# Moving row gathers and index look-ups between two stages of a graph network, and adding rows on TensorE in a shared loop

## The chip, the cores and the metric

The kernel runs on one core of one Trainium2 chip. The metric is the device time of one execution in microseconds (us). The engines that matter here are TensorE (PE), VectorE (DVE), ScalarE (ACT), GpSimd (POOL), which issues all gathers and scatters by index, and SyncE (SP), which issues the plain transfers. About 0.3% of the time, some 19 us, is what a measurement of this kernel can tell from no change.

## The reference, cut to what matters

50000 nodes with 256 features each and 25000 edges, sorted by destination, run through four graph layers one after the other:

1. sage: the mean of the source rows of a node's edges, `relu([x, mean] @ W + b)`, divided by its norm, added to x, then layer norm.
2. attention over the edges: `h = x @ W.T`, edge weights from a softmax over each destination, sum, residual, layer norm.
3. two graph convolutions with layer norms, relu and residuals, a projection, layer norm.
4. two graph attention layers with four heads and self loops, elu after each, residual, layer norm.

For the change three lines of it are seen again below: `x[src]` (source rows by index), `elu(h)` = max(h, 0) + min(exp(h), 1) - 1, and `layernorm(x3 + elu(h2))` at the end of the last layer.

## The kernel before, in words

Nodes are put into 396 tiles of 128 rows. The first 198 tiles (the lo half) hold the nodes that receive edges, and, in slots left free, "holes": nodes without edges that fill these slots. The other 198 tiles (the hi half) hold only nodes without edges. Each half is worked in 99 pairs of tiles; a pair is the unit of every loop. Nodes without edges need no sum over edges, so the hi half runs ahead and beside the lo half wherever an engine has room. A loop is written as stages with lags, in half steps of a pair (`in_turn`): a stage (lag, kind, f) works on the pair that entered lag half steps ago; kind 0 is the lo half and kind 1 the hi half. Each engine works through its own list in order, and waits on counting semaphores. Loops of PE, DVE, ACT and SP are hardware loops over nine pairs; POOL's lists are written out in full.

What sets the order of the work around the change:

- `node_order` (from L623). DVE and PE build two histograms. From the first come `order` (which node stands in which hi slot) and the list of holes in DRAM (`holes`); from the second the list `code`, which says for each node where it stands. POOL then runs one list: 99 gathers `hole(t)` (L679), each of which fetches one column of 128 node numbers for the lo tiles (`nodelo`); then 99 rounds of two gathers of 128 input rows for a hi pair (`sage.gather`, L989, tile `xs`) and one hole; then 198 scatters that write the place of the lo nodes into `code` (L692); two gathers `lastpos` (L696); and 198 gathers `srcpos` (L700), which look up for every edge where its source node stands. `srcpos` is needed from the layer after sage on. Meanwhile PE, ACT, DVE and SP run the sage layer of the hi half (`HiSage`, table `t_x`; its rows come from POOL's gathers, nine pairs of buffers) and after it both convolutions' hi part (`HiConvolutions`, tiles `xs`, `zhi`, `yhi`, `t`), which needs nothing of POOL.
- `sage_phase` (from L1703), the sage layer of the lo half. POOL gathers per pair two tiles of source rows (`rows<-in_x_dram,src`) and two of the nodes' own rows (`xlo<-in_x_dram,nodelo`), nine pairs ahead at most.
- Each phase ends with all its transfers landed and a barrier of all engines.
- `first_gat_phase` (from L2701). The lo half runs the first attention layer of four heads (with the matmuls for the second), and in the same loop the hi half runs the end of the last one (`HiLastGat`, L1612): elu, residual with x3, layer norm, scatter of the rows to the output. On DVE the hi part is two passes over 128 x 512 values: L1668 computes min(exp, 1) + max(h, 0), L1673 subtracts 1 and adds x3; then the statistics. PE had no part in it. The last phase, `last_gat_phase`, does the same end for the lo half in another way: PE adds x3 and max(h, 0) into a PSUM bank `base` by matmuls with the identity matrix (L2943, L2944), and DVE makes one pass, min(exp, 1) + base (L3007). The constant -1 is left out there, since a layer norm follows that takes the mean away.

Of the kernel before, what the change touches and what calls it, by code (L numbers as in the profile page):

```python
# [9 lines left out]
ALU = mybir.AluOpType  # L10
# [5 lines left out]
N = 50000  # L16
# [9 lines left out]
GT = 2  # L26
ETILES = 198
# [4 lines left out]
PAIRS = ETILES // GT  # L32
# [12 lines left out]
BANK = 512  # L45
CHUNK = 9
NCHUNK = ETILES // CHUNK


def build(nc, a, out):  # L50
# [569 lines left out]
                link(last_)  # L620


def node_order(nc, a, g):  # L623

    LEAD = 99
    PARTS, PERBANK = 3, 50
    with Phase(nc) as ph:
        RING = 6
# [6 lines left out]
        hole, rank, cum, tot = (ph.sb(n, [P, ETILES]) for n in ("hole", "rank", "cum", "tot"))  # L635
# [4 lines left out]
        place, natural, hist, sofar, total, orders, hirank, code = (  # L640
            ph.sb(n, [P, NQ]) for n in ("place", "natural", "hist", "sofar", "total", "orders", "hirank", "codes"))
# [16 lines left out]
        with nc.Block() as block:  # L658
# [11 lines left out]
            @block.gpsimd  # L670
            def _(pool):
                pool.iota(iotaq[:], [[1, NQ]], base=0, channel_multiplier=0, allow_small_or_imprecise_dtypes=True).then_inc(bases, 1)
                pool.iota(natural[:], [[P, NQ]], base=0, channel_multiplier=1, allow_small_or_imprecise_dtypes=True).then_inc(bases, 1)
                pool.iota(lopos[:], [[1, ETILES]], base=0, channel_multiplier=NQ).then_inc(bases, 1)
                pool.wait_ge(ranked, 1)
                pool.wait_ge(written, 16)

                def hole(t):
                    pool.indirect_dma_start(g["nodelo"][:, t:t + 1], None, g["holes"],  # L679
                                            bass.IndirectOffsetOnAxis(rankx[:, t:t + 1], 0), bounds_check=LO - 1,  # L680
                                            oob_is_err=False).then_inc(held, 16)
                for t in range(LEAD):
                    hole(t)
                pool.wait_ge(asked, 3)
                for m in range(PAIRS):
                    sage.gather(pool, m)
                    hole(LEAD + m)
                pool.wait_ge(held, ETILES * 16)
                pool.wait_ge(traced, 16)
                pool.wait_ge(bases, 3)  # L690
                for t in range(ETILES):
                    pool.indirect_dma_start(g["code"], bass.IndirectOffsetOnAxis(g["nodelo"][:, t:t + 1], 0), lopos[:, t:t + 1], None,  # L692
                                            bounds_check=N - 1, oob_is_err=False).then_inc(scattered, 16)
                pool.wait_ge(scattered, ETILES * 16)
                for h in range(2):
                    pool.indirect_dma_start(g["lastpos"][:, h:h + 1], None, g["code"],  # L696
                                            bass.IndirectOffsetOnAxis(g["lastnode"][:, h:h + 1], 0), bounds_check=N - 1,
                                            oob_is_err=False).then_inc(srced, 16)
                for t in range(ETILES):
                    pool.indirect_dma_start(g["srcpos"][:, t:t + 1], None, g["code"],  # L700
                                            bass.IndirectOffsetOnAxis(g["src"][:, t:t + 1], 0), bounds_check=N - 1,
                                            oob_is_err=False).then_inc(srced, 16)
                pool.wait_ge(srced, (ETILES + 2) * 16)

            @block.tensor
            def _(pe):
# [192 lines left out]
def need(eng, sem, turn, back=0):  # L899

    n = turn.count(1, 1 - back)
    if isinstance(n, int) and n <= 0:
        return
    if not isinstance(n, int):
        assert PEEL * HALF + turn.off + 1 - back >= 1
    eng.wait_ge(sem, n)


def landed(eng, sems, turn, size):

    ring = len(sems)
    eng.wait_ge(sems[turn.slot(ring)], turn.turns(ring, size))
# [73 lines left out]
def gathers(pool, out, table, idx, m, sem):  # L986

    for j in range(GT):
        pool.indirect_dma_start(out[:, j, :], None, table, bass.IndirectOffsetOnAxis(idx[:, m * GT + j:m * GT + j + 1], 0),  # L989
                                bounds_check=table.shape[0] - 1, oob_is_err=False).then_inc(sem, 16)  # L990


def tiled(table, wide):

    return table.rearrange("(p t) c -> p t c", t=wide)
# [616 lines left out]
class HiLastGat:  # L1612


    def __init__(self, ph, g):
        R, RG = 3, 9
        self.g, self.R, self.RG = g, R, RG
        row = [P, GT, D]
        self.passed = ph.sem("passed_hi")
        self.p, self.ex, self.above, self.x3 = ([ph.sb(f"{k}{s}", row) for s in range(R)] for k in ("phi", "exhi", "abovehi", "x3hi"))  # L1620
        self.y, self.o = ([ph.sb(f"{k}{s}", row) for s in range(RG)] for k in ("yhi", "ohi"))
        self.stat = Batches(ph, "hi")
        self.loaded, self.in_x3 = ph.ring("in_p", R), ph.ring("in_x3", R)
        self.scattered = ph.ring("scattered", RG)
        self.exped, self.lifted, self.added, self.made = (ph.sem(n + "_hi") for n in ("exped", "lifted", "added", "made"))
        self.ps, self.x3s = tiled(g["p2"], NQ), tiled(g["x3"], NQ)

    def scatter(self, pool, m):
# [8 lines left out]
    def on_sync(self, sp):  # L1637
        def loads(t):
            need(sp, self.exped, t, back=self.R)
            load(sp, self.ps, self.p, self.loaded, t, ETILES)  # L1640
            need(sp, self.added, t, back=self.R)
            load(sp, self.x3s, self.x3, self.in_x3, t, ETILES)
        return [(0, 1, loads)]

    def on_scalar(self, act):
        def elus(t):
            s = t.slot(self.R)
            landed(act, self.loaded, t, 16)
            need(act, self.added, t, back=self.R)
            act.activation(self.ex[s][:], self.p[s][:], ACT.Exp)  # L1650
            act.activation(self.above[s][:], self.p[s][:], ACT.Relu).then_inc(self.exped, 1)

        def stds(t):
            self.stat.roots(act, t, self.g["eps"][:])

        def outs(t):
            need(act, self.stat.weighed, t)
            freed(act, self.scattered, t, 16 * GT)
            self.stat.scaled(act, self.o[t.slot(self.RG)], self.y[t.slot(self.RG)], t).then_inc(self.made, 1)
        return [(12, 1, outs), (5, 1, stds), (2, 1, elus)]  # L1660

    def on_vector(self, dve, steps):
        R, stat = self.R, self.stat

        def ys(t):
            s, r = t.slot(R), t.slot(self.RG)
            need(dve, self.exped, t)
            dve.scalar_tensor_tensor(self.ex[s][:], self.ex[s][:], 1.0, self.above[s][:], ALU.min, ALU.add).then_inc(self.lifted, 1)  # L1668
            yield
            need(dve, self.lifted, t)  # L1670
            landed(dve, self.in_x3, t, 16)
            need(dve, self.made, t, back=self.RG)
            dve.scalar_tensor_tensor(self.y[r][:], self.ex[s][:], -1.0, self.x3[s][:], ALU.add, ALU.add).then_inc(self.added, 1)  # L1673
            yield
            need(dve, self.added, t)
            last = yield from moments(dve, steps, self.passed, self.y[r], stat.st[s], stat.mv[:, r, :, :])
            last.then_inc(stat.spread, 1)

        def weights(t):
            yield from stat.weights(dve, steps, t)  # L1680
        return [(7, 1, weights), (3, 1, ys)]

# [18 lines left out]
def sage_phase(nc, a, g):  # L1703


    RG, R = 9, 3
    x = a["x"]
    with Phase(nc) as ph:
# [14 lines left out]
        (hotted, summed, turned_a, carry_done, turned, copied, product, rectified, squared, normed, added, made, marked) = (  # L1723
            ph.sem(n) for n in ("hotted", "summed", "turned_a", "carry_done", "turned", "copied", "product", "rectified", "squared",
                                "normed", "added", "made", "marked"))
        x1s, marks = tiled(g["x1"], NQ), tiled(g["marks"], NQ)
        with nc.Block() as block:
            @block.gpsimd
            def _(pool):
                pool.wait_ge(zeroed, 1)  # L1730
                for m in range(PAIRS):
                    s = m % RG
                    if m >= RG:
                        pool.wait_ge(summed, m - RG + 1)
                    gathers(pool, rows[s], x, g["src"], m, got_rows[s])
                    if m >= RG:
                        pool.wait_ge(added, m - RG + 1)
                    gathers(pool, xlo[s], x, g["nodelo"], m, got_x[s])

            @block.sync  # L1740
            def _(sp):
# [959 lines left out]
def first_gat_phase(nc, g):  # L2701
# [3 lines left out]
    with Phase(nc) as ph:  # L2705
# [30 lines left out]
        with nc.Block() as block:  # L2736
# [29 lines left out]
            def _(pe):  # L2766
# [16 lines left out]
                def products(t):  # L2783
# [4 lines left out]
                        for c in range(2):  # L2788
                            last = pe.matmul(po[:, j, 0:CW], vT[t.slot(R)][:, c, j, :], g["g2w"][:, c, :], start=False, stop=(c == 1))  # L2789
                    last.then_inc(product, 1)  # L2790
                in_turn(pe, [(6, 0, transposes), (8, 0, products), (1, 0, sums)])

            @block.scalar
            def _(act):
# [248 lines left out]
```

## Time and profile before

| what | us |
|---|---|
| median of 3 runs (6177.63 to 6192.43) | 6188.65 |
| profiled execution, its own time | 6192.48 |
| its span, first to last instruction | 6190.8 |
| node_order from the first hole to the last look-up | 268 to 1412 |
| lo half of sage, first gather to last store | 1431 to 2035 |
| the shared loop of the first attention layer, about | 4621 to 5255 |

The profile is of one execution; the times of its rows are microseconds from the span's start. An engine's busy time counts its instructions and not its waits. A gather or scatter of POOL has a row for the time in which POOL prepares its descriptors; the transfer follows. A float32 matmul has two records, and records overlap, so the cost of a group of matmuls in a row is read from start to start.

### The profile page before, as it was taken

How to read it: one execution, taken by the hardware profiler on the slowest of the kernel's cores; microseconds unless marked ns; L12 is line 12 of the kernel's file. 1: busy time of each engine (PE TensorE's matmuls, PEld its weight loads, DVE VectorE, ACT ScalarE, POOL GpSimd, SP SyncE). 2: the span in 40 equal slices, each digit the busy share in tenths (PEclk: the TensorE clock that was granted, in tenths of full speed). 3: DMA queues.
4: the chain of work that ended last, by engine and by line, in shares of the span. 5: the costliest groups of instructions: out<-in, count | busy, mean ns of one | idle time of the engine just before them, and what ended most of it. 6: DMA issues, size and time to landing. Idle time of an engine off the chain costs nothing. (4 is left out here: it accounts for less than half of the span.)

```text
span 6190.8 us, 108855 instructions
## 1 busy us (share of the span) xinstructions
PE 4553.6 (74%) x23950; PEld 3633.1 (59%) x23950; DVE 4729.3 (76%) x16303; ACT 3154.2 (51%) x6743; POOL 3394.6 (55%) x3190
## 2 busy tenths in 40 slices
PE   1528769977999699697777799996958888005776
PEld 1214447865777588576666688885745555004665
DVE  6927767866888688797988788887569998208887
ACT  0008866754666355255444455553738888003555
POOL 0277777776775660264433322223747775764776
PEclk6869989988999899799999899998979999557887
DMA  3005679633443677376666566665848887204665
GB/s 67 1 11 193 197 148 161 177 125 103 142 142 116 202 245 241 124 250 207 197 186 192 186 211 208 207 204 156 224 132 251 252 252 218 59 3 130 190 192 160
DMA packets 695304, 1030.99 MB, mean 167 GB/s; under 512 B 233289, under 2 KB 293147, under 8 KB 694974
## 3 DMA queue, kind: packets, MB, share of 16 engines
q1 hardware_dynamic: 561662, 766.68, 40.4%
q0 software_dynamic: 133312, 261.08, 15.8%
q14 instruction: 266, 2.18, 0.1%
q8 instruction: 64, 1.05, 0.1%
HBM read 608.15 MB, written 420.58 MB: 166 GB/s over the span
## 5 line engine op out<-in xcount | busy, mean ns | idle before, releaser
L989 POOL DMA_INDIRECT rows<-t_p,srcpos x396 | 436.2, 1102 | 256.4 <-POOLq L140 136.2
L989 POOL DMA_INDIRECT rows<-t_z,srcpos x198 | 200.9, 1015 | 542.9 <-PE pa L2542 437.0
L1957 POOL DMA_INDIRECT got<-t_scores,srcpos x396 | 420.7, 1062 | 127.5 <-issue 127.5
L989 POOL DMA_INDIRECT rows<-t_x,srcpos x198 | 197.8, 999 | 376.3 <-POOLq L140 276.3
L989 POOL DMA_INDIRECT rows<-t_xz,srcpos x198 | 199.8, 1009 | 337.5 <-PE pa L2382 257.9
L679 POOL DMA_INDIRECT nodelo<-t_holes,rankx x198 | 249.9, 1262 | 189.8 <-DMA t_holes<-holesT 129.8
L1032 DVE SCALAR_TENSOR_TENSOR aT<-aT,wside 128x2 f32<-128x2 f32 x1584 | 275.5, 216 | 45.4 <-ACT aT L1792 9.7
L1631 POOL DMA_INDIRECT out_dram<-ohi,order x198 | 217.3, 1098 | 144.0 <-ACT ohi L1608 92.9
L974 PE MATMUL bank<-ident,xs 128*128 128x128 f32 x792 | 127.1, 284 | 214.3 <-DMA xs<-in_x_dram,order 176.5
L982 PE MATMUL po<-w6T,aT 128*128 128x256 f32 x792 | 206.8, 406 | 77.2 <-DVE aT L1032 77.1
L2902 POOL DMA_INDIRECT out_dram<-o,nodelo x198 | 214.8, 1085 | 82.5 <-issue 52.0
L989 POOL DMA_INDIRECT rows<-in_x_dram,src x198 | 213.5, 1078 | 78.9 <-issue 58.5
L2789 PE MATMUL po<-g2w,vT 128*128 128x264 f32 x792 | 256.4, 451 | 0.0
L2943 PE MATMUL base<-x,ident 128*128 128x256 f32 x396 | 157.2, 485 | 130.5 <-ACT above L2955 127.4
L700 POOL DMA_INDIRECT srcpos<-t_code,src x198 | 217.6, 1099 | 63.2 <-issue 63.2
L692 POOL DMA_INDIRECT t_code<-lopos,nodelo x198 | 209.2, 1057 | 71.5 <-issue 68.8
L974 PEld LDWEIGHTS bank<-ident,xs 128*128 128x128 f32 x792 | 92.6, 143 | 264.4 <-DMA xs<-in_x_dram,order 204.4
L989 POOL DMA_INDIRECT xlo<-in_x_dram,nodelo x198 | 204.2, 1031 | 73.8 <-issue 61.1
L1122 ACT ACTIVATE xTs<-bank 128x512 f32<-128x512 f32 x99 | 56.9, 575 | 362.5 <-PE bank L974 362.5
L1957 POOL DMA_INDIRECT got<-t_marks,srcpos x198 | 201.9, 1020 | 64.2 <-issue 64.2
L989 POOL DMA_INDIRECT xs<-in_x_dram,order x198 | 198.8, 1004 | 60.4 <-issue 57.3
L1780 PE MATMUL po<-w,xT 128*128 128x256 f32 x792 | 229.0, 412 | 0.0
(592 smaller groups left out, 16518.0 us busy)
## 6 DMA issues: line engine op xcount, KB each, us to landing
t_x<-x SPq DMA_DIRECT2D x198, 256.0 KB
t_p<-p SPq DMA_DIRECT2D x198, 256.0 KB
phi<-t_p SPq DMA_DIRECT2D x198, 256.0 KB, 3.3
plo<-t_p SPq DMA_DIRECT2D x198, 256.0 KB
t_x<-x1s SPq DMA_DIRECT2D x99, 256.0 KB
t_xz<-x1s SPq DMA_DIRECT2D x99, 256.0 KB
xs<-t_x SPq DMA_DIRECT2D x99, 256.0 KB
t_z<-zhi SPq DMA_DIRECT2D x99, 256.0 KB
```

The costliest lines, as they stand in the source:

```text
L679: pool.indirect_dma_start(g["nodelo"][:, t:t + 1], None, g["holes"], bass.IndirectOffsetOnAxis(rankx[:, t:t + 1], 0), bounds_check=LO - 1, ...
L692: pool.indirect_dma_start(g["code"], bass.IndirectOffsetOnAxis(g["nodelo"][:, t:t + 1], 0), lopos[:, t:t + 1], None, bounds_check=N - 1, o ...
L700: pool.indirect_dma_start(g["srcpos"][:, t:t + 1], None, g["code"], bass.IndirectOffsetOnAxis(g["src"][:, t:t + 1], 0), bounds_check=N - 1 ...
L974: last = pe.transpose(bank[:, c, j, :], x[:, j, c * P:(c + 1) * P], ident[:])
L982: ins = pe.matmul(bank[:, j, 0:hi - lo], xT[:, c, j, :], w[:, c, lo:hi], start=first and c == 0, stop=(c == 1))
L989: pool.indirect_dma_start(out[:, j, :], None, table, bass.IndirectOffsetOnAxis(idx[:, m * GT + j:m * GT + j + 1], 0), bounds_check=table.s ...
L1032: last = dve.scalar_tensor_tensor(aT[:, :, j, c:c + 1], p[:, :, c:c + 1], w[:, turn.tile(j), side], aT[:, :, j, c:c + 1], ALU.mult, ALU.add)
L1631: pool.indirect_dma_start(self.g["out"], bass.IndirectOffsetOnAxis(self.g["order"][:, ETILES + m * GT + j:ETILES + m * GT + j + 1], 0), se ...
L1780: last = pe.matmul(po[:, j, :], part[s][:, c, j, :], g["w0"][:, 2 * k + c, :], start=False, stop=(k == 1 and c == 1))
L1957: pool.indirect_dma_start(got[:, t, :], None, src, bass.IndirectOffsetOnAxis(g["srcpos"][:, t:t + 1], 0), bounds_check=P * NQ - 1, oob_is_ ...
L2789: last = pe.matmul(po[:, j, 0:CW], vT[t.slot(R)][:, c, j, :], g["g2w"][:, c, :], start=False, stop=(c == 1))
L2902: pool.indirect_dma_start(g["out"], bass.IndirectOffsetOnAxis(g["nodelo"][:, m * GT + j:m * GT + j + 1], 0), o[m % RG][:, j, :], None, bou ...
```

## The change

Three parts:

1. In `node_order` POOL's first run of holes is cut from 99 to 16; then follow the 99 rounds of two row gathers and one hole as before, and then the 83 holes that are left.
2. Of the 198 look-ups `srcpos`, 60 stay at the end of `node_order`; 138 move into POOL's list of `sage_phase`, one or two of them after each pair's four gathers.
3. In the shared loop of `first_gat_phase` PE adds x3 and max(h, 0) of the hi pair into three new PSUM banks `basehi` (two matmuls for each of the two tiles), DVE's two passes become one, which reads `base` from PSUM, and the stages behind it move back by one half step.

```diff
+EARLY = 60
+def source_place(pool, g, t, sem):
+    pool.indirect_dma_start(g["srcpos"][:, t:t + 1], None, g["code"], bass.IndirectOffsetOnAxis(g["src"][:, t:t + 1], 0),
+                            bounds_check=N - 1, oob_is_err=False).then_inc(sem, 16)
 def node_order(nc, a, g):
-    LEAD = 99
+    LEAD = 16
...
                 for m in range(PAIRS):
                     sage.gather(pool, m)
                     hole(LEAD + m)
+                for t in range(LEAD + PAIRS, ETILES):
+                    hole(t)
...
-                for t in range(ETILES):
-                    pool.indirect_dma_start(g["srcpos"][:, t:t + 1], None, g["code"], ...
-                pool.wait_ge(srced, (ETILES + 2) * 16)
+                for t in range(EARLY):
+                    source_place(pool, g, t, srced)
+                pool.wait_ge(srced, (EARLY + 2) * 16)
...
 class HiLastGat:
+        self.base = [ph.ps(f"basehi{s}", row) for s in range(R)]
...
-            need(sp, self.added, t, back=self.R)
+            need(sp, self.laid, t, back=self.R)
             load(sp, self.x3s, self.x3, self.in_x3, t, ETILES)
...
+    def on_tensor(self, pe):
+        ident = self.g["ident"]
+        def bases(t):
+            s = t.slot(self.R)
+            need(pe, self.exped, t)
+            landed(pe, self.in_x3, t, 16)
+            need(pe, self.added, t, back=self.R)
+            for j in range(GT):
+                pe.matmul(self.base[s][:, j, :], ident[:], self.x3[s][:, j, :], start=True, stop=False)
+                last = pe.matmul(self.base[s][:, j, :], ident[:], self.above[s][:, j, :], start=False, stop=True)
+            last.then_inc(self.laid, 1)
+        return [(3, 1, bases)]
...
-        return [(12, 1, outs), (5, 1, stds), (2, 1, elus)]
+        return [(13, 1, outs), (6, 1, stds), (2, 1, elus)]
...
-            need(dve, self.exped, t)
-            dve.scalar_tensor_tensor(self.ex[s][:], self.ex[s][:], 1.0, self.above[s][:], ALU.min, ALU.add).then_inc(self.lifted, 1)
-            yield
-            need(dve, self.lifted, t)
-            landed(dve, self.in_x3, t, 16)
+            need(dve, self.laid, t)
             need(dve, self.made, t, back=self.RG)
-            dve.scalar_tensor_tensor(self.y[r][:], self.ex[s][:], -1.0, self.x3[s][:], ALU.add, ALU.add).then_inc(self.added, 1)
+            dve.scalar_tensor_tensor(self.y[r][:], self.ex[s][:], 1.0, self.base[s][:], ALU.min, ALU.add).then_inc(self.added, 1)
...
-        return [(7, 1, weights), (3, 1, ys)]
+        return [(8, 1, weights), (4, 1, ys)]
...
 def sage_phase(nc, a, g):
                     gathers(pool, xlo[s], x, g["nodelo"], m, got_x[s])
+                    for t in range(EARLY + m * (ETILES - EARLY) // PAIRS, EARLY + (m + 1) * (ETILES - EARLY) // PAIRS):
+                        source_place(pool, g, t, srced)
+                pool.wait_ge(srced, (ETILES - EARLY) * 16)
...
 def first_gat_phase(nc, g):
-                in_turn(pe, [(6, 0, transposes), (8, 0, products), (1, 0, sums)])
+                in_turn(pe, [(6, 0, transposes), (8, 0, products), (1, 0, sums)] + hi.on_tensor(pe))
```

## Rows read from the trace of the kernel before

**Rows 1.** The page's first line.

```profile
span 6190.8 us, 108855 instructions
```

**Rows 2.** Busy time in stretches: window, its length, PE, PEld, DVE, ACT, POOL, clock, DMA share, GB/s.

```profile
850.00:1118.00 268.00, 213.55 (x1128) 181.57 (x1128) 191.65 (x602) 165.59 (x334) 201.21 (x191) 0.93 0.94 148
1118.00:1352.00 234.00, 228.35 (x1248) 199.18 (x1248) 209.10 (x632) 183.46 (x369) 173.85 (x154) 1.00 0.52 175
...
1430.00:2037.00 607.00, 569.56 (x2970) 451.71 (x2970) 501.36 (x2478) 400.07 (x1089) 417.67 (x396) 0.97 0.44 131
...
4640.00:5240.00 600.00, 483.61 (x2098) 334.89 (x2099) 574.66 (x1500) 494.25 (x850) 416.79 (x369) 0.92 0.81 249
...
1000.00:1100.00 100.00, 92.55 (x500) 79.27 (x499) 81.67 (x249) 71.65 (x145) 77.27 (x72) 1.00 1.00 161
...
1200.00:1300.00 100.00, 100.00 (x555) 88.22 (x555) 90.97 (x278) 80.06 (x164) 76.69 (x68) 1.00 0.52 181
```

**Rows 3.** The same view of POOL alone, in other stretches.

```profile
340.00:441.00 101.00, 77.54 (x78) 0.53 0.02 3
441.00:838.00 397.00, 305.61 (x298) 0.98 0.58 188
...
1131.00:1352.00 221.00, 171.78 (x153) 1.00 0.50 175
...
1430.00:1830.00 400.00, 309.64 (x295) 0.97 0.48 140
```

**Rows 4.** PE's waits, 445 to 846 us: for whom, us in total, times, longest.

```profile
PE bank L974 <- DMA xs<-in_x_dram,order: 176.5, 97, 95.7
```

**Rows 5.** Timeline of POOL: start us, us, instruction, idle before it.

```profile
336.37 3.06 POOL L679 DMA_INDIRECT nodelo<-t_holes,rankx  x1 [0.30 <-issue]
...
839.84 1.22 POOL L692 DMA_INDIRECT t_code<-lopos,nodelo  x1 [2.68 <-DMA nodelo<-t_holes,rankx]
...
1410.87 1.00 POOL L700 DMA_INDIRECT srcpos<-t_code,src  x1 [0.31 <-issue]
```

**Rows 6.** Timeline: ends and beginnings of stages, all engines.

```profile
880.09 1.11 PE L974 MATMUL bank<-ident,xs 128*128 128x128 f32 x4 [34.09 <-DMA xs<-t_x]
...
1345.09 7.74 SPq L2180 DMA_DIRECT2D t_y<-t  x4
...
1422.75 0.07 DVE L1827 MEMSET sc<- 128x16 f32 x1 [70.27 <-PEq L140]
...
1430.73 1.00 POOL L989 DMA_INDIRECT rows<-in_x_dram,src  x1 [18.87 <-DVE rows L1831]
...
2021.47 0.26 PE L1777 MATMUL po<-b,ones 3*128 3x256 bf16 x1 [0.78 <-ACT relu L1803]
...
2034.91 0.33 SPq L2180 DMA_DIRECT2D t_marks<-sc  x1
```

**Rows 7.** Timeline of PE in the sage layer, one group of two successive pairs.

```profile
1705.60 1.05 PE L1763 MATMUL pa<-hot,rows 128*128 128x128 f32 x8
...
1711.19 1.05 PE L1763 MATMUL pa<-hot,rows 128*128 128x128 f32 x8
```

**Rows 8.** Groups of instructions, 4700 to 5200 us: busy, mean ns, idle before them.

```profile
L1668 DVE SCALAR_TENSOR_TENSOR exhi<-exhi,abovehi 128x512 f32<-128x512 f32 x80 | 53.8, 672 | 2.8 <-ACT abovehi L1651 2.8
```

**Rows 9.** Timeline of PE in the shared loop, start us, us.

```profile
4917.24 0.63 PE L974 MATMUL pv<-ident,v 128*128 128x128 f32 x4
4917.80 0.28 PE L2787 MATMUL po<-b,ones 3*128 3x264 bf16 x1
...
4920.31 0.59 PE L2773 MATMUL pg<-rows,hot 128*128 128x256 f32 x2
```

**Rows 10.** Timeline of PE in the last loop, sums, then the matmuls into base.

```profile
5900.07 0.59 PE L2932 MATMUL pg<-rows,hot 128*128 128x256 f32 x2
...
5901.30 0.68 PE L2943 MATMUL base<-x,ident 128*128 128x256 f32 x2
...
5902.25 0.59 PE L2943 MATMUL base<-x,ident 128*128 128x256 f32 x2
```

More of the change, by code:

```diff
@@ L698, in _ @@
                                             oob_is_err=False).then_inc(srced, 16)
-                for t in range(ETILES):
-                    pool.indirect_dma_start(g["srcpos"][:, t:t + 1], None, g["code"],
-                                            bass.IndirectOffsetOnAxis(g["src"][:, t:t + 1], 0), bounds_check=N - 1,
-                                            oob_is_err=False).then_inc(srced, 16)
-                pool.wait_ge(srced, (ETILES + 2) * 16)
+                for t in range(EARLY):
+                    source_place(pool, g, t, srced)
+                pool.wait_ge(srced, (EARLY + 2) * 16)
             @block.tensor
@@ L1624, in __init__ @@
         self.scattered = ph.ring("scattered", RG)
-        self.exped, self.lifted, self.added, self.made = (ph.sem(n + "_hi") for n in ("exped", "lifted", "added", "made"))
+        self.exped, self.laid, self.added, self.made = (ph.sem(n + "_hi") for n in ("exped", "laid", "added", "made"))
+        self.base = [ph.ps(f"basehi{s}", row) for s in range(R)]
         self.ps, self.x3s = tiled(g["p2"], NQ), tiled(g["x3"], NQ)
@@ L1725, in sage_phase @@
                                 "normed", "added", "made", "marked"))
+        srced = ph.sem("srced")
         x1s, marks = tiled(g["x1"], NQ), tiled(g["marks"], NQ)
```

## The prediction

> **What bounds the kernel now.** I read the busy time by stretches first, then the timelines around the three places, then the waits. The kernel is a row of stages with barriers between them, so each stage has its own bound, and the gains and losses of stages add up. The span is 6190.8 us and the profiled execution's own time 6192.48, so 1.7 us lie around it [rows 1].
>
> *Node order, 268 to 1412 us: POOL's list.* In its quiet stretch POOL issues 78 gathers in 101 us, 1.30 us each; between hi gathers and holes 298 in 397 us, 1.33 each; beside the convolutions 153 in 221, 1.44 each [rows 3]. The hi sage loop waits for those gathers: PE spends 176.5 us on them, 95.7 before the first pair and some 81 inside the loop [rows 4]. The convolutions begin at 880 and their last store is issued at about 1352.8, but the next stage starts at 1422.75, because POOL looks up sources until 1411.9 [rows 5, 6]. So both ends of this stage hang on POOL.
>
> *Sage, lo half, 1431 to 2035 us: TensorE.* PE is busy 570 of 607 us at 0.97 of the clock, 2970 records or 30 per pair [rows 2]; a pair is 5.59 us when nothing stalls [rows 7] and (2034.9 - 1430.7) / 99 = 6.1 with fill and drain. POOL is saturated for the first 400 us as well, 295 gathers, 1.356 us each [rows 3], 5.4 us per pair: it leads by nine pairs, and only just.
>
> *Shared loop, 4621 to 5255 us: VectorE.* DVE is busy 575 of 600 us, PE 484, ACT 494 [rows 2]. 2098 PE records at 21.9 per pair are 96 pairs in 600 us, 6.25 us each.
>
> **Part 1 and 2 in node order: what goes.** The first 22 holes run at 3.37 us beside the second histogram (the row at 336.4 is one of them [rows 5]), until about 340; that stretch only changes from holes to 16 holes and six gathers. The 83 holes taken out of the front stood in the quiet stretch: 83 x 1.30 = 108 us. PE is free for the hi sage loop from about 350 (445.9 less 95.7 [rows 4]) and the first pair will have landed by then; four to five pairs will be issued, less than the nine buffers, so POOL isn't stopped. The loop stays POOL's at 3 x 1.33 us per pair, starts 95 us earlier and ends 108 us earlier, and so does the start of the convolutions: 772 for 880.
>
> The 83 holes come back behind the gathers. Partly beside the convolutions, they cost 1.33 to 1.44; at 1.38 they take 114 us, and the scatters start at about 846 instead of 839.8 [rows 3, 5]. This is hidden: POOL's scatters and what waits behind them take 291 us as before (839.8 to about 1131), so its 60 look-ups end at 1137 + 60 x 1.44 = 1224, and the convolutions end later. They have 47 pairs in 268 us beside the scatters (1128 records of 24, with the fill) and 52 in 234 us after them, 4.5 a pair; in full flow 500 records per 100 us beside scatters, with DMA at 1.00, and 555 after them, 23.1 pairs or 4.33 us each [rows 2]. Shifted, they spend 278 us instead of 238 beside scatters; at 10% slower that is 4 us, and I take 4.5. Their last store goes out at 1352.8 - 108 + 4.5 = 1249. It needs 3 us to land, and the 8.5 us that lie between the last look-up's landing and the next stage (1411.9 + 2.4 to 1422.75 [rows 5, 6]): the next stage starts at 1261 instead of 1422.75. **Gain 162 us**; bounds: 108 if the convolutions gave nothing more (they are late by the 54 us), 184 if POOL's 138 x 1.33 all counted.
>
> **Part 2 in sage: what is added.** POOL's list grows from 396 to 534 entries. Behind each look-up stand the next pair's gathers, and PE waits for them. A look-up has the price of a gather, since 1.30 to 1.44 covers all kinds [rows 3]. DVE's work is the same over a longer stage, so I take 1.346, between 1.30 (quiet) and 1.356 (here): 534 x 1.346 = 719 us. POOL is the bound: 5.39 entries or 7.26 us a pair, against 5.6 to 6.1 of PE. Now PE follows POOL by one pair. The last xlo gather is issued two look-ups before the end, lands 2.4 us later; then PE has transposes (0.6) and the two products of the last pairs, one of which waited behind them (4.3), and from the last product to the last store 13.4 us as now [rows 6], with a slower clock for an often idle PE some 1.5 more. 719 - 2.7 + 2.4 + 0.6 + 4.3 + 13.4 + 1.5 = 738.5, against 604.2. **Loss 134 us**; bounds: 534 x 1.30 gives 110, 534 x 1.40 gives 163.
>
> The page GPSIMD Engine Reference of the Trainium skill (section 8, key points) says that GpSimd and VectorE share SBUF interfaces and get in each other's way when VectorE reads two SBUF inputs or runs in a two-port mode. The trace agrees: 3.37 us beside the histogram, 1.30 in the quiet, 1.356 beside sage [rows 3, 5]. It speaks against moving look-ups from the quiet end of node order (the last ran at 1.31 [rows 5]) to sage, and the 1.346 pays for that.
>
> **Part 3, the shared loop.** DVE loses one pass of 0.67 us [rows 8] and keeps one at much the same price; with its hand-over that is 6.25 - 0.6 = 5.6 us per pair. PE gets four matmuls of 128x256 float32; in the last loop a tile of them takes 0.95 us from start to start, 1.90 a pair [rows 10]. The other PE groups of a pair without stalls: sums 1.23 (5900.07 to 5901.30 [rows 10]), transposes 0.56, products 2.51 [rows 9]. Together 6.2 us. The bound changes from DVE at 6.25 to PE at 6.2. How near PE gets to its sum: the convolutions ran at 4.33, their floor; sage needed 6.1 against 5.59 [rows 6, 7], 9% more, of which fill and drain are a good part. I take 1.5%: 6.29, **loss 4 us**; bounds: 6.2 x 99 gives -5, 6.2 x 1.04 = 6.45 gives +20. The new wait of DVE for `laid` costs nothing as long as PE's bases stand one half step earlier: DVE has 0.6 us of slack a pair. ACT (494 of 600) gets its outs in the half step in which it had less to do. x3's buffers come free earlier, at PE instead of DVE.
>
> Sum: -162 + 134 + 4 = -24 us; 6192.5 - 24 = 6168.5 for a profiled execution; the profiled one lay 3.8 above the median, so 6188.65 - 24 = 6165 us.
>
> **The rivals.**
>
> *A, the forecast*, 6165 (own range 6145 to 6187), chance 0.58.
>
> *B, scatters hold the convolutions.* They already ran at 20.8 pairs per 100 us with DMA at 1.00 of its time, 23.1 at 0.52 [rows 2]. If beside scatters they run 10% slower still for 278 us, the stage ends 28 us later: 6193. For: DMA is nearly full. Against: before, the same scatters ran beside the same loop. Chance 0.20.
>
> *C, slower: TensorE's clock in the shared loop.* This loop's granted clock is 0.92, between its levels of 2.4 and 1.2 GHz [rows 2]; it is lower after PE has waited (four transposes take 1.11 us after 34 us of idling [rows 6], 0.63 in this loop [rows 9]); today DVE's bound hides it. If PE becomes the bound and the clock goes on dipping to the mean of about 0.88, a pair takes 6.2 / 0.88 = 7.0 us, 99 x 0.79 = 78 more than now instead of 4: 6239. It decides from 0.92 on: 6.74 gives +49 and 6210. Against: a PE that is the bound hardly waits, and in the convolutions it had 1.00 [rows 2]. Chance 0.09.
>
> *D, DVE's relief counts.* PE's sum may overlap better than I read it: then 5.6 a pair, -64 us, 6097. Chance 0.10. The page Perfetto Trace Analysis of the Trainium skill (section Identifying the Most-Contended Engine) judges TensorE by weight-load busy share, not by matmul share. That share is 56% here [rows 2], which speaks for room and for 6097; I go by starts, which gave 6.2.
>
> *E, the moved look-ups don't delay sage* (POOL only fills waits): 6031. Against: POOL is saturated for 400 us. Chance 0.03.
>
> **Numbers.** The likeliest is A, 6165. 0.3% is 18.6 us: faster is below 6170. A gives 0.36 faster and 0.22 same, B 0.02 and 0.17 and 0.01 slower, C 0.01 same and 0.08 slower, D 0.10 and E 0.03 faster: faster 0.51, same 0.40, slower 0.09. The range 6130 to 6203 holds A and B and leaves most of C, D and E out.
>
> **What would show it.** In the changed profile: hi sage's first transposes at 350, convolutions from about 772; the next stage's memsets near 1261; POOL with 1.34 to 1.36 us per entry throughout sage, PE waiting on `rows` there, the stage some 740 us long; in the shared loop PE busy over 95% at a clock near 1.0, DVE below 92%, a pair 6.2 to 6.4 us. Wrong would be: PE's clock in the shared loop below 0.95; convolutions longer than 480 us; sage's entries above 1.40 us or POOL waiting for buffers.

## The result, and the profile after

The changed kernel takes 6176.79 us (median of 12 runs, 6165.82 to 6188.75) against 6190.41 us for the kernel before, a ratio of 0.9981 with an interval of 0.9972 to 0.999: some 12 us faster, where 24 were forecast. The small difference is what is left of large ones, two of which I had sized wrongly in opposite directions. The first line of the profile page:

```profile
span 6174.1 us, 110422 instructions
```

It was 6190.8 [rows 1], so the profiled executions differ by 16.7 us. POOL's timeline shows where. Its columns are the start, the duration, the instruction and, in brackets, the idle time before it. These are the first gather of lo sage, the first of the next stage and the first of the shared loop:

```profile
1245.49 0.99 POOL L997 DMA_INDIRECT rows<-in_x_dram,src  x1 [15.93 <-DVE rows L1854]
...
1985.13 1.02 POOL L1980 DMA_INDIRECT got<-t_marks,srcpos  x1 [0.31 <-issue]
...
4564.97 1.00 POOL L997 DMA_INDIRECT rows<-t_p,srcpos  x1 [67.36 <-POOLq L142]
```

The same three in the kernel before:

```profile
1430.73 1.00 POOL L989 DMA_INDIRECT rows<-in_x_dram,src  x1 [18.87 <-DVE rows L1831]
...
2041.05 1.01 POOL L1957 DMA_INDIRECT got<-t_marks,srcpos  x1 [0.30 <-issue]
...
4621.43 1.00 POOL L989 DMA_INDIRECT rows<-t_p,srcpos  x1 [69.77 <-POOLq L140]
```

The shared loop ends with the last scatter of `ohi` on this timeline, at 5271.2 us before and 5258.5 after. The reader subtracts column by column:

| stretch | before | after | difference | forecast |
|---|---|---|---|---|
| node order, up to lo sage's first gather | 1430.7 | 1245.5 | -185.2 | -162 |
| lo sage, up to the next stage's first `got` | 610.3 | 739.6 | +129.3 | +134 |
| the stages between | 2580.4 | 2579.9 | -0.5 | 0 |
| shared loop, first gather to last `ohi` scatter | 649.8 | 693.5 | +43.7 | +4 |
| what follows | 919.6 | 915.6 | -4.0 | 0 |

The busy time by windows of the changed kernel (columns as in [rows 2]): the convolutions beside the scatters, all of lo sage, the middle of the shared loop, and 80 us of its start:

```profile
846.00:1132.00 286.00, 272.31 (x1480) 236.10 (x1479) 243.60 (x743) 214.23 (x433) 218.07 (x198) 1.00 0.98 169
...
1245.00:1985.00 740.00, 603.73 (x2970) 457.84 (x2970) 504.67 (x2476) 404.15 (x1089) 554.36 (x536) 0.96 0.36 108
4640.00:5240.00 600.00, 560.56 (x2637) 436.21 (x2636) 482.74 (x1285) 463.80 (x794) 366.86 (x335) 0.94 0.77 227
4640.00:4720.00 80.00, 80.00 (x399) 63.38 (x398) 72.59 (x195) 70.40 (x123) 59.26 (x54) 1.00 0.88 266
```

The last two rows are the riddle of this case. In its first 18 pairs the shared loop does what part 3 was meant to do: TensorE is busy for 80 of 80 us at 1.00 of its clock, and ScalarE's activations recur every 18.08 us for three pairs, 6.03 us a pair. Over the whole loop TensorE is busy for 93%, its clock is 0.94, VectorE has fallen from 575 to 483 of 600 us [rows 2], and the loop is longer than before.

The waits after 4700 us (for whom, us in total, times, the longest), VectorE's first, then TensorE's:

```profile
DVE yhi L1692 <- PE basehi L1664: 41.1, 63, 3.8
DVE rows L2848 <- issue: 34.3, 8, 4.8
DVE ag L2857 <- issue: 15.7, 8, 2.4
...
PE pg L2796 <- DVE ag L2862: 39.4, 8, 5.9
```

Eight times VectorE stands still for 3.5 to 4.8 us with "issue" as the reason, which means that it waited for nothing that this view shows. Eight times TensorE waits for it. The stage has 11 turns of nine pairs; two are written out ahead of the loop, and nine turns in a loop have eight jumps back. The gaps lie some 63 us apart, one turn. One of them on VectorE's timeline:

```profile
4915.75 0.25 DVE L1015 BATCH_NORM_AGGREGATE mv_hi<-st_hi 128x2 f32<-128x6 f32 x2 [0.15 <-DVE st_hi L1009]
4920.76 0.75 DVE L2848 TENSOR_TENSOR rows<-rows,alpha 128x512 f32<-128x512 f32 x1 [4.76 <-issue]
4921.43 0.47 DVE L2850 TENSOR_SCALAR hot<-iota,slot 128x128 f32<-128x128 f32 x2
4923.80 0.48 DVE L2857 SCALAR_TENSOR_TENSOR ag<-ag,wlane,pg 128x256 f32<-128x256 f32 x1 [1.90 <-issue]
```

and what TensorE makes of it:

```profile
4917.75 0.59 PE L1663 MATMUL basehi<-x3hi,ident 128*128 128x256 f32 x2
...
4925.02 1.19 PE L2796 MATMUL pg<-rows,hot 128*128 128x256 f32 x2 [5.38 <-DVE ag L2862]
...
4927.57 1.09 PE L982 MATMUL pv<-ident,v 128*128 128x128 f32 x4
...
4933.23 1.00 PE L1663 MATMUL basehi<-x3hi,ident 128*128 128x256 f32 x2
```

TensorE idles 5.38 us and then comes back at the lower level of its clock: from the sums to the first base it needs 8.21 us (4925.02 to 4933.23), with transposes of 1.09 us instead of 0.63. A few microseconds earlier, in the same loop, that stretch takes 4.30 (4913.45 to 4917.75). The granted clock of 4925.0 to 4933.5 us is 0.50. So a jump costs some 5 us of waiting and some 4 of slow clock. A turn with a jump takes 62.98 us (4737.35 to 5178.19 on TensorE's timeline, seven turns); nine pairs at 6.03 are 54.24; the difference is 8.7, and eight of them are 70 us.

Two more views tell what stands in the gap. The first is of the line at which the loop is written (L953): COMPARE_BRANCH is VectorE's jump and FUSED_REGOPS the first instruction behind it, each with the start of its first and of its last one.

```profile
L953 DVEq COMPARE_BRANCH  x8: 63/63/63, 4728.7 to 5169.3; - x8
L953 DVEq FUSED_REGOPS  x8: 62/63/63, 4732.7 to 5173.2; - x8
```

The first lies 4.0 us behind its jump and the last 3.9. In the kernel before, the same two lines of the same loop (L945) are 0.3 to 0.4 us apart:

```profile
L945 DVEq COMPARE_BRANCH  x8: 56/56/63, 4791.5 to 5186.2; - x8
L945 DVEq FUSED_REGOPS  x8: 62/63/63, 4791.9 to 5186.6; - x8
```

The second is the transfer queue over which the engines get their instructions (packets, MB, share), over 440 us of the loop, 4740 to 5180 us in the changed kernel and then 4800 to 5240 in the one before:

```profile
q14 instruction: 39, 0.32, 0.2%
...
q14 instruction: 4, 0.03, 0.0%
```

So the changed kernel fetches instructions again in every turn, and the kernel before doesn't.

**Theory J**, as I had it before the runs: VectorE's jump back leaves it without instructions for 4 us and more. While VectorE is the bound, its work is queued up and covers this; once it is no longer the bound, it waits for TensorE's bases in every pair, has nothing queued when the jump comes, and the gap is open. The theory has two halves, that the jump makes the gap, and that queued work decides whether it costs anything. The runs bear out the first and, as will be seen, not the second. **Rival C**, mine from the prediction: TensorE is the bound and its clock dips; four matmuls more a pair are too much.

### The profile page after: what moved, and what is told of

The parts are those of the page before. It is cut to its first block and busy times, and to the rows that moved or that the text cites. A ratio compares the mean times of both kernels' runs of the same rounds, so it can differ in the third digit from the quotient of the medians.

```text
span 6174.1 us, 110422 instructions
## 1 busy us (share of the span) xinstructions
PE 4701.7 (76%) x24742; PEld 3775.2 (61%) x24742; DVE 4678.6 (76%) x16204; ACT 3160.4 (51%) x6743; POOL 3381.2 (55%) x3190
## 5 line engine op out<-in xcount | busy, mean ns | idle before, releaser
L2812 PE MATMUL po<-g2w,vT 128*128 128x264 f32 x792 | 243.4, 432 | 0.0
L1119 PE MATMUL bank<-w,xTs 128*128 128x256 f32 x792 | 224.2, 405 | 0.0
L1009 DVE BATCH_NORM_STATS2 st_lo<-y 128x6 f32<-128x256 f32 x594 | 221.4, 414 | 3.5
L990 PE MATMUL po<-w1T,aT 128*128 128x256 f32 x792 | 199.0, 394 | 30.6 <-DVE aT L1040 30.1
```

The costliest lines, as they stand in the source:

```text
L990: ins = pe.matmul(bank[:, j, 0:hi - lo], xT[:, c, j, :], w[:, c, lo:hi], start=first and c == 0, stop=(c == 1))
L1009: last = dve.bn_stats(st[:, j, :], y[:, j, :])
L1119: last = pe.matmul(self.po[s][:, j, :], self.xT[s][:, c, j, :], g["w0"][:, c, :], start=False, stop=(c == 1))
```

## Experiments

**Which part costs.** The first run leaves the shared loop as it was, the second changes only it.

```
# no_third: the changed kernel, HiLastGat as before, and
-  in_turn(pe, [(6, 0, transposes), (8, 0, products), (1, 0, sums)] + hi.on_tensor(pe))
+  in_turn(pe, [(6, 0, transposes), (8, 0, products), (1, 0, sums)])
# third_alone: the kernel before, with HiLastGat and this line of the changed one
```

> The changed kernel with the shared head loop as it was before (parts 1 and 2 alone). In the profile of the changed kernel the first gather of that loop is issued 56 us earlier than before (4565.0 for 4621.4) and its last scatter only 13 us earlier, so both theories put some 43 us of loss into the loop. Expected if stages add up: -56 us against before, about 6134, the loop 650 us long and 6.25 us a pair. If instead the earlier stages gave less than the one profile says, and the loop's loss is an accident of that execution, it is nearer to 6177.

Measured: 6142.06 us, ratio 0.9922 (0.9908 to 0.9936), -48 us. The loop takes 649.1 us.

> The kernel before with the shared head loop of the changed one alone (part 3). Expected: +40 to +45 us, about 6232, eight gaps of DVE of 4 to 5 us, one per turn of its loop of nine pairs, each followed by TensorE at the lower level of its clock. My own step of the prediction would give +4, 6194. If parts 1 and 2 are what disturbs the loop (POOL's places, the DMA queues), part 3 alone costs much less than 40.

Measured: 6235.88 us, ratio 1.0073 (1.0061 to 1.0085), +45 us. The loop takes 692.5 us, as in the changed kernel. In the loop part 3 costs the same with the others (44 us) and without them (43), so it isn't disturbed by them. By the whole kernels it is 35 and 45 us; in the profiled executions the difference lies ahead of the loop, most of it in node order (lo sage's first gather at 1253.7 us in no_third, 1245.5 in the changed kernel), which part 3 doesn't touch. Without part 3 the change would have been four times as good.

**The jump.** VectorE's program of this one loop is written out for all 11 turns; the other engines keep their loops.

```
 def in_turn(eng, stages, steps=None, links=(0, 0), rounds=0, flat=False):
-    for k in range(PEEL):
+    for k in range(NIT if flat else PEEL):
         for r in range(SL):
             step(k, r)
+    if flat:
+        for r in range(last):
+            step(NIT + r // SL, r % SL)
+        return
...
-  in_turn(dve, [...] + hi.on_vector(dve, steps), steps, links=(2, 1), rounds=3)
+  in_turn(dve, [...] + hi.on_vector(dve, steps), steps, links=(2, 1), rounds=3, flat=True)
```

> The changed kernel with VectorE's program of the shared head loop written out for all its turns, so that VectorE doesn't jump back in it; the other engines keep their loops, and what is computed stays the same. Theory J (the jump back, once in nine pairs, leaves VectorE without instructions for 4 us and more now that it has no backlog of them; TensorE waits for it and then runs for some 9 us at the lower clock): all eight gaps go, the loop runs at the 6.03 us a pair of its first 18 pairs, 8 x 8.8 = 70 us less, 6107. Rival C (TensorE is the bound of the loop and its clock dips for other reasons, the bases are simply too much): no change, 6177, clock still about 0.93.

Measured: 6117.64 us, ratio 0.988 (0.9865 to 0.9895), 59 us below the changed kernel. The loop takes 623.6 us (4575.8 to 5199.4), 69.9 less than the 693.5, which is the 8 x 8.7 of theory J; node order gave 6 us less in this profiled execution than in that of the changed kernel (first lo gather at 1251.6), and the rest of the shortfall is spread likewise over the stages ahead. Its window:

```profile
4640.00:5180.00 540.00, 540.00 (x2688) 427.16 (x2687) 479.94 (x1311) 472.35 (x807) 398.31 (x343) 1.00 0.86 257
```

TensorE is busy 540 of 540 us at 1.00 of the clock. It has the same matmuls as in the changed kernel, so rival C falls: the clock didn't dip by itself, it dipped after the eight waits.

**More work for VectorE.** If VectorE's queue covers the jump, giving VectorE a needless pass must make the changed kernel faster.

```
             need(dve, self.laid, t)
+            dve.scalar_tensor_tensor(self.ex[s][:], self.ex[s][:], 1.0, self.ex[s][:], ALU.min, ALU.min).then_inc(self.lifted, 1)
+            yield
+            need(dve, self.lifted, t)
             need(dve, self.made, t, back=self.RG)
```

> The changed kernel with a pass of VectorE more in the hi half of the shared head loop (min(ex, 1) on 128x512 in place, which changes nothing in the output), some 0.6 us a pair; TensorE keeps the bases. Theory J: VectorE is the bound again at about 6.25 us a pair, its jumps are hidden again, TensorE is not left waiting; the loop takes 650 us instead of 693, so that more work makes the kernel faster: 6134. Rival C: VectorE's pass can only add to a loop that TensorE bounds: 6177 to 6200. A third view, that the gaps stay whoever is the bound: 6.25 x 99 + 8 x 8 = 6200 and more.

Measured: 6150.92 us, ratio 0.9939 (0.9925 to 0.9953), 26 us below the changed kernel although it does more. The loop takes 657.2 us, 7 more than expected; I haven't taken those apart. VectorE's waits after 4700 us, all that are listed:

```profile
DVE mv_hi L1015 <- DVE st_hi L1009: 11.9, 78, 0.2
DVE rows L2852 <- issue: 4.4, 8, 0.6
```

One every 57.8 us, the pauses at the jumps are 0.6 us at most instead of 4.8. That looks like the cover, but it isn't. The two lines of the jump and the instruction queue (4745 to 5185 us) in this run:

```profile
L953 DVEq COMPARE_BRANCH  x8: 56/56/63, 4741.4 to 5145.9; - x8
L953 DVEq FUSED_REGOPS  x8: 62/63/63, 4741.7 to 5146.3; - x8
...
q14 instruction: 4, 0.03, 0.0%
```

VectorE takes up its next instruction 0.3 to 0.4 us after the jump, not 4.0, and there are 4 packets of instructions for 39: no fetch was left that anything could cover. The pass made VectorE busier, and it also made its program longer, and this run can't tell by which of the two the fetches ended.

**The jump in the kernel before.** The same writing out, where VectorE is the bound (the diff is that of flat_dve, on the kernel before).

> The kernel before, with VectorE's program of the shared head loop written out for all its turns. In the trace of before, VectorE has no gap of over 1.2 us in this loop at all. Theory J (the jump costs VectorE nothing while its work is queued up, which is so while it is the bound): no change, within 5 us of 6190, a pair 6.25 us. Rival K (a jump always costs VectorE some 4 us and more, and the writing out helps whoever is the bound): 8 x 4 to 8 x 8 us less, 6130 to 6160.

Measured: 6192.76 us, ratio 1.0003 (0.9994 to 1.0013). Nothing, so rival K falls: the jump is free there. The rows above say why: in that kernel the jump took 0.3 to 0.4 us and no instructions were fetched for it.

**Fewer jumps.** VectorE's loop gets a body of 18 pairs.

```
+    first = PEEL + (NIT - PEEL) % 2 if double else PEEL
+        with eng.Fori(0, (NIT - first) // 2) as j:
+            ...
+            for half in range(2):
+                for r in range(SL):
+                    step(j * 2 + (first + half), r)
```

> The changed kernel, in which VectorE's loop of the shared head loop has a body of 18 pairs instead of nine: it jumps back three times instead of eight. Theory J, with the price that the changed kernel shows (a turn of nine pairs takes 63 us with a jump and 54.2 without, 8.8 us): the loop takes 693.5 - 5 x 8.8 = 650 us, the kernel 6177 - 44 = 6133. If the gaps belong to the turns of TensorE's, ScalarE's or SyncE's loops, which stay as they are: eight gaps and 6177.

Measured: 6120.01 us, ratio 0.9883 (0.9868 to 0.9898). Three gaps, at 4833, 4950 and 5064 us, and a loop of 643.8 us (4556.6 to 5200.4): 20.2 over the one without jumps, 6.7 for each. The count of gaps follows VectorE's jumps and nobody else's, since the other engines still jump eight times. The price was lower than the 8.8 expected: the second gap of 1.3 to 2.4 us at `ag` is missing in these three, and TensorE waits 2.4 to 3.1 us instead of 3.7 to 5.9. Why the second gap depends on the body I haven't settled. The time is 13 us better than expected, 6 of it from the loop.

**The other loops.** The trace of before shows such gaps in three more stages. In the first GCN stage (3000 to 3400 us), VectorE's waits and TensorE's:

```profile
DVE own L2430 <- issue: 27.4, 7, 4.4
DVE add L2438 <- issue: 7.4, 7, 1.1
...
PE pa L2381 <- DVE hot L2431: 30.1, 18, 4.4
```

In the second GCN stage (3600 to 4160 us) VectorE has them too, and TensorE has no wait for VectorE of over 1.3 us:

```profile
DVE sc L2695 <- issue: 23.4, 15, 3.2
...
PE po L982 <- DVE z L2678: 8.9, 7, 1.3
```

> The changed kernel with VectorE's programs of all the staged loops written out, not only that of the shared head loop. In the trace of before, three other loops show VectorE's gap once in nine pairs: lo sage (3.4 to 3.9 us), the first GCN stage (3.3 to 4.4 us, then 1.1) and the second (2.9 to 3.2 us). Theory J with the cover read from the waits: in the first GCN stage TensorE waits 3.5 to 4.4 us each time, and 8 such waits with the slower clock behind them give 35 to 60 us; in the second TensorE is busy throughout and nothing comes of it; in sage POOL is the bound now and nothing comes of it either. So 6117 - 45 = 6072. Rival (each gap is given back by slack elsewhere, as in the second GCN stage): 6117, as with the shared loop alone.

The edit is `flat=True` on every `in_turn(dve, ...)`. Measured: 6032.31 us, ratio 0.9746 (0.9733 to 0.9759), 85 us below flat_dve where 45 were expected. By the starts of POOL's gathers, against the changed kernel: from the first GCN's first gather to the second's 516.2 instead of 562.2 us, -46, as the waits say; the second with what follows it 764.3 instead of 779.0, -15, where I had put nothing; lo sage 735.7 instead of 739.6. TensorE and VectorE in the first GCN:

```profile
PE po L994 <- DVE aT L1044: 53.8, 71, 1.0
...
PE pa L2408 <- DVE hot L2458: 0.5, 2, 0.3
```

The 30.1 us of TensorE's waits for `hot` are 0.5 now. In the second GCN stage the gap was not wholly hidden: the 8.9 us of short waits for `z` stood right there in the row, and I had read past them because none was long. Over the whole stage TensorE waits ten times for `z` before, 13.2 us, and three times, 4.3 us, with the loops written out, which is 9 of the 15 us. Against flat_dve the profiled execution is 88 us shorter, and 66 of them lie in these two; the rest is 12 us in node order and 6 each in lo sage and in the stages up to the first GCN, and I haven't separated what the written-out loops gave of it and what differs between executions anyway.

> All of VectorE's staged loops written out, with parts 1 and 2 and without part 3: VectorE keeps both passes of the shared head loop. Theory J: without jumps part 3 is worth what the bounds say, VectorE at 6.25 us a pair against TensorE at 6.03, and the traces of the loop, 649 against 624 us: this kernel is 25 us slower than the one with part 3, 6057. Rival (part 3 brings nothing, TensorE's and VectorE's bounds are the same within the measurement): 6032.

Measured: 6056.26 us, ratio 0.9782 (0.9769 to 0.9795), 24 us slower than with part 3. With the jumps gone, part 3 is worth 24 us; with them it cost 44 in its loop.

> As the kernel with all of VectorE's staged loops written out (6032), and those of TensorE, ScalarE and SyncE as well. In its trace TensorE and ScalarE show no gap of over 1.5 us that nothing explains. Theory J: where an engine's jump leaves no gap on the path there is nothing to gain, 6032 within 6. Rival (each engine's jump costs something that the records don't show as a gap): 10 to 40 us less.

Measured: 6030.98 us, ratio 0.9741 (0.9728 to 0.9754): the same as with VectorE's loops alone. The edit makes `flat=True` the default. The jumps of TensorE, ScalarE and SyncE cost nothing here.

**Parts 1 and 2 apart.**

```
# first_alone: the kernel before with
-    LEAD = 99
+    LEAD = 16
+                for t in range(LEAD + PAIRS, ETILES):
+                    hole(t)
# second_alone: no_third with LEAD = 99 again
```

> The kernel before with part 1 alone: 16 holes ahead of the hi gathers instead of 99, the rest behind them; all 198 look-ups of sources stay in node order. Theory P (POOL's list is full from 322 us to the end of node order, and only its length sets that end): the convolutions start and end over 100 us earlier and POOL's look-ups still end where they did, so no change, 6190 within 5. My prediction's reading of part 1 as 108 us off the front would, taken alone, give 6082.

Measured: 6190.93 us, ratio 1.0 (0.9991 to 1.0009). The last hi gather ends 108 us earlier, and POOL's last look-up ends at 1413.4 instead of 1411.9.

> The kernel before with part 2 alone: 99 holes ahead of the hi gathers, 60 look-ups in node order and 138 between the gathers of the lo sage loop. Theory P: node order now ends with the convolutions, whose last store is issued at 1353 and which the next stage follows by some 11 us, 1364 for 1423, so -59; sage +129 as in the changed kernel; together +70, 6260. With part 1 alone at nothing the two parts would then give -50 only together. Rival (the parts simply add): what part 1 alone gives and this one sum up to -50.

Measured: 6239.52 us, ratio 1.008 (1.0066 to 1.0093), +51 us; node order ended 78 us earlier instead of 59, since the convolutions gave their last store 11 us earlier in this execution than before, and the next stage's memsets stand 3 us behind it, not 11: the longer distance of before belonged to POOL's last look-up. Part 1 alone is 0, part 2 alone +51, both -48. They aren't worth anything by themselves: part 1 makes room at the end of TensorE's work, part 2 empties POOL's list so that the stage can end there.

**How many look-ups to move.**

> As the kernel with all of VectorE's staged loops written out (6032), with 140 instead of 60 look-ups in node order and 58 instead of 138 in lo sage. Theory P (POOL's list bounds both stages end to end, and a look-up costs 1.30 us here and 1.33 there): +104 us in node order, -107 in sage, 6029. Rival (TensorE's 5.6 to 6.1 us a pair are the bound of sage before POOL's 454 entries are: 6.1 x 99 = 604 us, only 105 less; or beside fewer look-ups sage is faster than POOL's list says): 6032 to 6050.

The edit is `EARLY = 140`. Measured: 6037.01 us, ratio 0.9754 (0.974 to 0.9767). Lo sage's first gather is at 1344.4 us instead of 1239.4, the next stage's at 1977.2 instead of 1975.1. 105 us went from one stage to the other and none of it was gained. POOL works almost without a break from 268 us to the end of lo sage, so a look-up costs the same wherever it stands; what parts 1 and 2 bring is idle time that POOL had in lo sage. There 396 entries of 1.34, 531 us, stood in 610; now 534 entries, 715 us, stand in 740. That is 54 of the 56 us by which these two stages together are shorter.

## Why the prediction was wrong, step by step

**Node order, -162 forecast, -185 measured (-177 to -191 in the profiled executions of all kernels with these two parts and 60 look-ups in node order).** The hi sage loop started at 349.65 us (350 forecast) and its gathers ended 107.8 us earlier (108); the scatters began at 845.9 (846), the 60 look-ups ended at 1229.6 (1224). The start of the convolutions missed, 756 for 772: I had shifted the gap of 34.1 us between hi sage and convolutions [rows 6] as it was, and it shrank to 18.2. In the kernel before, hi sage's last stores ran beside the first scatters; now the scatters start 108 us after that loop; that this is the reason isn't shown by a run. The convolutions themselves took 463.7 us from the first transposes to the last store, where 472.7 were taken from before and 4.5 added: beside the scatters they made 1480 records in 286 us, 517 in 100 us, against 500 in full flow before [rows 2]. These two give 29 us; the end then hung on POOL's last look-up again, which took 6 back: the memsets came at 1237.5 instead of 1261. Rival B, that the scatters hold the convolutions, is refuted.

**Lo sage, +134 forecast, +129 measured.** 534 entries in 714.7 us, 1.338 each for 1.346; TensorE waited for `xlo` and `rows`. This step held. The page GPSIMD Engine Reference of the Trainium skill (section 8, key points), by which GpSimd and VectorE get in each other's way, had argued for more than the quiet 1.30: the trace agrees, 1.338 beside sage, though no run here separates VectorE's part in it from that of the other traffic.

**Shared loop, +4 forecast, +44 measured. This is the step that failed.** The sum of this loop, TensorE's 6.29 us a pair for 99 pairs, had no term for VectorE standing still at the jump of its own loop; that was put at nothing, without a reason. It measured 70 us, eight jumps of 8.7 us. The rest of the step was too dark: 6.03 us a pair for 6.2 or 6.29, as the bases take 1.73 us a pair (four starts 0.43 apart) and not 1.90, and no overhead came on top; the loop of 623.6 us without jumps is 26 below the 649.8 of before. 70 less 26 is the 44. The sentence that the new wait of DVE for `laid` costs nothing held: that wait is in flat_dve as well. In the window "PE over 95%, clock near 1.0, a pair 6.2 to 6.4", only the first 18 pairs and the kernel without jumps come near, at 6.03; the test that I had set for being wrong, a clock below 0.95, came in at 0.94.

Rival C named nearly the right loss, 49 us, for the wrong reason: it let the clock of 0.92 dip for an engine that is the bound. flat_dve has the same matmuls at 1.00. Rival D had VectorE's relief count for 64 us; 26 are there to be had, as TensorE's list ends it. Rival E, that the look-ups don't delay sage, is refuted by the 129 us.

**Could it have been read from the trace of before?** Only in part. That VectorE can stand still at its loop's jump, and what this costs, stands there: eight gaps of 3.4 to 3.9 us in lo sage, and in the first GCN stage the seven shown above, with waits of TensorE behind them. That part 3 would bring the shared loop to this doesn't. The rule that suggests itself, that the gap comes wherever VectorE isn't the bound, is refuted by the same trace. In the convolutions TensorE was busy for 299 of 310 us and VectorE for 269 (1010 to 1320 us), and VectorE's jumps took 0.3 to 0.4 us:

```profile
L945 DVEq COMPARE_BRANCH  x7: 56/56/56, 1049.9 to 1291.0; - x7
L945 DVEq FUSED_REGOPS  x7: 62/63/63, 1050.2 to 1291.3; - x7
```

The hi sage loop (VectorE busy 256 of 330 us) and the last loop (330 of 380) have no such gap either. The instruction queue sorts the loops: 40 packets in 400 us of lo sage (1600 to 2000), 4 in 310 us of the convolutions. The length of the loop matters, but not alone. Counted from jump to jump in the traces, with VectorE's register, branch and semaphore instructions, the loops of 357, 384 and 398 records stall, as does the one of 556 in half_jumps, and those of 266 and fewer don't; but the shared loop stalls with 279 records (changed kernel) and doesn't with 288 (more_dve) or 294 (before). So its place in VectorE's program may count as well. No run moves the loop alone, and why part 3 made this loop fetch stays open.

The Trainium skill has a matching rule, on the page Runtime: NRT & Kernel Launch, section Instruction fetch mechanics: a taken branch whose target lies outside the fetched window of instructions forces a fetch before execution goes on. The trace agrees: the loop whose jumps take 4 us has 39 packets of instructions in 440 us, and where they take 0.3 to 0.4 us it has 4. By that rule the cost depends on whether the target is still at hand, and not on who the bound is.

## What to carry to other kernels

After a change to a loop, look on every engine for gaps with no cause that recur with the period of the loop, and at the instruction queue in the same stretch: a loop that was free of them can get them by an edit of its body, even one that makes it shorter. Writing out that engine's loop, the others keeping theirs, removed them (here 70 us in one stage, some 61 in two others). A run that adds work to an engine also changes its program, so it doesn't test the work alone. Moving work along a queue that is full from one stage to the next gains only the idle time of that queue, so count its entries over all the stages that it fills before sizing the ends. And a gain and a loss that nearly cancel are worth taking apart: of this change's three parts, two made 48 us and the third, as it stood, gave most of it back.

## What the runs showed of the hardware

The jump back of VectorE's loop leaves it idle 3.5 to 4.8 us in the shared loop of the changed kernel and 2.9 to 3.2 us in the second GCN stage, in the first with another gap of 1.3 to 2.4 us behind it. With it come some 39 packets of instructions of 8 KB in 440 us, for 4 where the same jump takes 0.3 to 0.4 us, as in the kernel before and in more_dve. Written out, VectorE's loop has 15 packets in 420 us (4740 to 5160 us of flat_dve) and no such gap. TensorE, at each of its eight waits of 3.7 to 5.9 us, fell to the lower of its levels, and the transposes behind each took 1.09 us for 0.63, so the clock nearly doubled the price of each wait. The jumps of the other engines made no measurable difference (6030.98 against 6032.31 us).
